# Block products with attention rows of two pairs on chip, and GpSimd's low parts in the output projection moved to VectorE

## What was changed

The attention rows of a round get a second pair of places (`places[0]`, which held `x` tiles, and `places[4]`, the third row of `w_stage`), so the rows of two rounds can be on chip; `x` tiles get three places in another rotation, and are loaded two tiles ahead instead of four. In the output projection, GpSimd's subtractions (two low parts of attention tiles, eight of sums of `Wo`, three of attention rows) are made by VectorE, and the orders of VectorE, ScalarE and the DMA queue are new. The arithmetic is the same.

```diff
-        x_slots = [keep["z"][:, p, :] for p in range(2)] + [keep["w_stage"][:, p, :] for p in range(2)]
+        places = [keep["z"][:, p, :] for p in range(2)] + [keep["w_stage"][:, p, :] for p in range(3)]
+        att_places = [att_raw[:, 0, :], att_raw[:, 1, :], places[0], places[4]]
...
+        def x_place(n):
+            if n < PLAIN:
+                return (0, 1, 4, 1)[n]
+            return 2 if n % 2 == 0 else (3, 1)[(n - PLAIN) // 2 % 2]
 
         def x_tile(n):
 
-            return x_slots[x_slot(n)]
+            return places[x_place(n)]
 
         def wait_x(engine, n):
 
-            engine.wait_ge(x_in[x_slot(n)], 16 * sum(x_slot(i) == x_slot(n) for i in range(n + 1)))
+            engine.wait_ge(x_in[x_place(n)], 16 * sum(x_place(i) == x_place(n) for i in range(n + 1)))
+
+        def att_place(n):
+
+            return n % 2 + 2 * (n >= PLAIN and (n - PLAIN) // 2 % 2 == 1)
+
+        def wait_att(engine, n):
+
+            engine.wait_ge(att_in[att_place(n)], 16 * sum(att_place(i) == att_place(n) for i in range(n + 1)))
...
+                if n >= PLAIN + 4:
+                    q = (n - PLAIN) // 2 - 2
+                    sp.wait_ge(att_sums, 4 * (q + 1))
                     wait_row_low(sp, q, (2, 3)[n % 2])
+                elif n >= PLAIN + 2:
+                    sp.wait_ge(y_out[0], 16 * (n - PLAIN - 1))
+                elif n >= PLAIN:
+                    sp.wait_ge(att_split_dve, n - PLAIN + 1)
                 elif n >= 2:
                     sp.wait_ge(att_split, n - 1)
                 tok = slice((n % QT) * P, (n % QT + 1) * P)
-                sp.dma_start(att_raw[:, n % 2, :].rearrange("p (h n) -> p h n", h=PAIRS), att_view[half, b][:, :, tok])\
-                  .then_inc(att_in[n % 2], 16)
+                sp.dma_start(att_places[att_place(n)].rearrange("p (h n) -> p h n", h=PAIRS), att_view[half, b][:, :, tok])\
+                  .then_inc(att_in[att_place(n)], 16)
...
-                if n in (PLAIN, PLAIN + 1):
-                    sp.wait_ge(sum_low_dve, 2 * QT)
-                    sp.wait_ge(sum_low_pool, 2 * QT)
+                if n == 2:
+                    wait_wo(sp, 5)
+                elif n == 3:
+                    sp.wait_ge(y_out[1], 16)
+                elif n in (PLAIN, PLAIN + 1):
+                    sp.wait_ge(sum_low_dve, 4 * QT)
+                elif n >= PLAIN + 2 and n % 2 == 0:
+                    sp.wait_ge(y_out[0], 16 * (n // 2))
                 elif n >= PLAIN + 2:
-                    sp.wait_ge(y_out[n % 2], 16 * (n // 2 - 1))
-                elif n >= 2:
-                    sp.wait_ge(y_out[n % 2], 16 * (n // 2))
-                sp.dma_start(x_tile(n), io["x"][tile_rows(n), :]).then_inc(x_in[x_slot(n)], 16)
+                    sp.wait_ge(y_out[1], 16 * (n // 2 - 1))
+                sp.dma_start(x_tile(n), io["x"][tile_rows(n), :]).then_inc(x_in[x_place(n)], 16)
...
             load_att(4)
+            load_x(2)
             load_rows(2)
             load_att(5)
-            load_x(2)
+            load_att(6)
             load_rows(3)
             store_y(1)
             load_z(3)
             load_x(3)
             store_y(2)
             load_z(4)
-            load_att(6)
             load_att(7)
             load_x(4)
             load_x(5)
             store_y(3)
             load_z(5)
-            load_x(6)
-            load_x(7)
+            load_att(8)
+            load_att(9)
...
             for n in range(PLAIN, TILES - 2, 2):
                 store_y(n)
-                if n + 2 < TILES:
-                    load_z(n + 2)
-                if n + 4 < TILES:
-                    load_att(n + 4)
+                load_z(n + 2)
                 store_y(n + 1)
-                if n + 4 < TILES:
-                    load_att(n + 5)
-                if n + 2 < TILES:
-                    load_z(n + 3)
-                if n + 4 < TILES:
-                    load_x(n + 4)
-                    load_x(n + 5)
+                load_z(n + 3)
+                load_x(n + 2)
+                load_x(n + 3)
+                if n + 6 < TILES:
+                    load_att(n + 6)
+                    load_att(n + 7)
...
                 for k in range(QT):
                     if k_ok is not None:
-                        pe.wait_ge(k_ok, 2 * k + 1)
+                        pe.wait_ge(k_ok, 4 * k + 1)
...
-            sums_high(0)
+            sums_high(0, 0)
+            sums_high(0, 1)
             silu(1, 1)
             att_hi(3, 1)
-            sums_high(1)
+            sums_high(1, 0)
+            sums_high(1, 1)
             silu(2, 0)
             op_hi(0, A11)
             op_hi(0, A12)
+            sums_high(2, 0)
+            sums_high(2, 1)
             op_hi(0, A22)
-            sums_high(2)
             op_hi(0, S1)
             op_hi(0, S2)
-            sums_high(3)
+            sums_high(3, 0)
+            part_copy(0, 0)
+            sums_high(3, 1)
             op_hi(0, S4)
+            part_copy(0, 2)
             op_hi(0, S3)
             silu(3, 1)
             for q in range(ROUNDS_W):
                 n = PLAIN + 2 * q
                 more = q + 1 < ROUNDS_W
-                part_copy(q, 0)
-                part_copy(q, 2)
+                if q >= 1:
+                    part_copy(q, 0)
+                    if more:
+                        op_hi(q + 1, A11)
+                    part_copy(q, 2)
+                    if more:
+                        op_hi(q + 1, S1)
                 part_copy(q, 1)
-                silu(n, 0)
-                if more:
+                if q == 0:
                     op_hi(q + 1, A11)
                     op_hi(q + 1, S1)
+                if more:
+                    op_hi(q + 1, S2)
+                silu(n, 0)
+                if more:
+                    op_hi(q + 1, S4)
                 silu(n + 1, 1)
                 if more:
-                    for op in (S2, S4, S3, A12, A22):
+                    for op in (S3, A12, A22):
...
+            def att_lo(n, p):
+                dve.wait_ge(att_high, n + 1)
+                dve.tensor_tensor(w_lo[p][:].rearrange("p k n -> p (k n)"), att_raw[:, p, :],
+                                  raw(w_hi[p][:]).rearrange("p k n -> p (k n)"), ALU.subtract).then_inc(att_split_dve, 1)
+
+            def sums_low(k, pair):
+
+                for count, (t, half, o) in enumerate((((T1, 0, 1), (T2, 1, 1)), ((T3, 0, 0), (T4, 1, 0)))[pair]):
+                    dve.wait_ge(wo_sum_high, 4 * k + 2 * pair + count + 1)
                     dve.tensor_tensor(wo_sum[t][PLO][:, k, :], wo_rows[k % 2][:, half, o * HALF:(o + 1) * HALF],
                                       raw(wo_sum[t][PHI][:, k, :]), ALU.subtract).then_inc(sum_low_dve, 1)
...
             gate(0, 0)
-            sums_low(0)
+            att_lo(2, 0)
+            for part in range(2):
+                sums_low(0, part)
+            att_lo(3, 1)
             for part in range(2):
                 sums(1, part)
-            sums_low(1)
+            for part in range(2):
+                sums_low(1, part)
             gate(1, 1)
             for part in range(2):
                 sums(2, part)
-            sums_low(2)
+            for part in range(2):
+                sums_low(2, part)
             gate(2, 0)
+            row_low(0, A11)
+            row_low(0, A12)
+            row_low(0, A22)
             row_sums(0, 0)
             sums(3, 0)
             op_low(0, S1)
             op_low(0, S2)
-            sums_low(3)
+            sums_low(3, 0)
             sums(3, 1)
             row_sums(0, 1)
             op_low(0, S4)
+            sums_low(3, 1)
             op_low(0, S3)
             gate(3, 1)
             for q in range(ROUNDS_W):
                 more = q + 1 < ROUNDS_W
-                if more:
+                if q == 0:
+                    block_sum(q, 1)
                     row_sums(q + 1, 0)
+                    block_sum(q, 2)
                     row_sums(q + 1, 1)
-                    row_low(q + 1, A11)
-                    op_low(q + 1, S1)
-                block_sum(q, 1)
-                block_sum(q, 2)
-                if more:
-                    op_low(q + 1, S2)
-                block_out(q, 1, 0, 1, False)
+                    for op in (A11, S1, S2, S4):
+                        row_low(q + 1, op) if op == A11 else op_low(q + 1, op)
+                    block_out(q, 1, 0, 1, False)
+                else:
+                    if more:
+                        row_sums(q + 1, 0)
+                        row_sums(q + 1, 1)
+                        row_low(q + 1, A11)
+                        op_low(q + 1, S1)
+                        op_low(q + 1, S2)
+                    block_sum(q, 1)
+                    if more:
+                        op_low(q + 1, S4)
+                    block_out(q, 1, 0, 1, False)
+                    block_sum(q, 2)
+                if more:
+                    op_low(q + 1, S3)
                 block_out(q, 2, 1, 1, False)
...
```

(126 more changed lines are left out.)

## The computation

```python
x = L0_attn_hidden_states            # (4, 512, 1024), float32
xn = _layernorm(x, axis=-1)
# attention: 16 heads of 64, rotary embedding, causal softmax
q = (xn @ Wq).reshape(b, s, 16, 64); k = ...; v = ...
out = einsum('bhqk,bhkd->bhqd', softmax(causal(q k^T / 8)), v).reshape(b, s, 1024)
s = out @ Wo                         # the output projection, 2048 x 1024 x 1024
z = (xn * in_scale) @ sign(weight).T * out_scale + bias    # a routed sign layer
x = x + s * silu(z)
```

## The kernel as it stood

| | before |
|---|---|
| median of 3 runs | 1169.35 us (1168.21 to 1170.07) |
| the profiled execution | 1168.12 us, span 1166.3 us |
| TensorE matmuls busy | 1123.5 us (96%) |
| VectorE busy | 800.5 us (69%) |
| ScalarE busy | 641.3 us (55%) |
| GpSimd busy | 410.2 us (35%) |
| DMA | 116.30 MB, mean 100 GB/s |

### Profiler output for the unedited kernel

One profiled execution on the slowest core, in us unless ns is written; L12 is line 12 of the kernel. 1 busy time (PEld: TensorE's weight loads), 2 busy tenths in 40 slices (PEclk: granted clock), 3 DMA queues, 4 the chain that ended last, 5 costly groups with the idle time before them and its releaser, 6 DMA issues.

```text
span 1166.3 us, 17770 instructions
## 1 busy us (share of the span) xinstructions
PE 1123.5 (96%) x5620; PEld 935.2 (80%) x5620; DVE 800.5 (69%) x1848; ACT 641.3 (55%) x1350; POOL 410.2 (35%) x253
## 2 busy tenths in 40 slices
PE   5899999999999999999999999999999999998988
PEld 4577777788888888888888888888888887876766
DVE  6757741477767777677676776767767778896556
ACT  6645543266655666556665566656665567542332
POOL 0434537343342433425334252342523533620000
PEclk9899999999999999999999999999999999998999
DMA  9425132220202202022350220202202035764663
GB/s 369 190 90 235 55 91 109 73 64 10 63 9 72 63 9 63 9 72 63 148 211 9 72 63 9 63 9 72 63 9 63 14 114 215 238 222 152 200 219 114
DMA packets 88719, 116.30 MB, mean 100 GB/s; under 512 B 3568, under 2 KB 69104, under 8 KB 87664
## 3 DMA queue, kind: packets, MB, share of 16 engines
q1 hardware_dynamic: 88688, 115.91, 29.6%
HBM read 82.35 MB, written 33.55 MB: 99 GB/s over the span
## 4 chain that ended last, share of the span: by engine, by line
PE 76%; DVE 12%; DMA 4%; issue 3%; ACT 2%; POOL 1%; SPq 0%; DVEq 0%; ACTq 0%; POOLq 0%
PE at_proj L44 15%; PE at_proj L46 15%; PE at_proj L45 15%; PE at_out L1121 7%; PE ff_z_ps L287 6%; PE at_pt L1108 6%; PE at_score L1090 3%; PE at_score L1091 3%; DMA rope_table<-att_store 3%; POOL ff_xs_lo L679 1%; PE at_proj L1075 1%; DVE w_lo L1643 1%; DVE xs_full L600 1%; DVE at_wo_sum_lo L1617 1%; PE ff_tr L219 1%
## 5 line engine op out<-in xcount | busy, mean ns | idle before, releaser
L44 PE MATMUL at_proj<-xn_hi,w_hi 128*128 128x512 f32 x824 | 333.6, 405 | 1.6 <-POOL w_lo L1773 0.8
L46 PE MATMUL at_proj<-xn_hi,w_lo 128*128 128x512 f32 x824 | 322.8, 392 | 0.0
L45 PE MATMUL at_proj<-xn_lo,w_hi 128*128 128x512 f32 x824 | 321.3, 390 | 0.0
L1757 POOL TENSOR_TENSOR at_turning<-at_turning,rope_table 128x512 f32<-128x512 f32 x64 | 83.0, 1297 | 289.3 <-DVE at_turning L1482 289.3
L46 PEld LDWEIGHTS at_proj<-xn_hi,w_lo 128*128 128x128 f32 x824 | 154.6, 188 | 34.5
L44 PEld LDWEIGHTS at_proj<-xn_hi,w_hi 128*128 128x128 f32 x824 | 154.9, 188 | 29.2 <-issue 1.2
L45 PEld LDWEIGHTS at_proj<-xn_lo,w_hi 128*128 128x128 f32 x824 | 155.3, 188 | 27.5
L1295 ACT ACTIVATE at_prob<-at_score,at_neg_max 128x512 f32<-128x512 f32 (+3 forms) x256 | 133.3, 525 | 71.2 <-DVE at_neg_max L1510 70.8
L1765 POOL TENSOR_TENSOR w_lo<-w_stage,w_hi 128x1024 fp32r<-128x1024 f32 x45 | 114.5, 2560 | 162.7 <-ACT w_hi L1257 162.7
L1304 ACT ACTIVATE at_pt_hi<-at_pt 128x512 fp32r<-128x512 f32 (+1 forms) x192 | 94.0, 524 | 99.9 <-PE at_pt L1108 99.1
L1527 DVE TENSOR_TENSOR at_pt_lo<-at_pt,at_pt_hi 128x512 fp32r<-128x512 f32 (+1 forms) x192 | 112.0, 597 | 42.2 <-ACT at_pt_hi L1304 41.2
(11 more groups left out here) (214 smaller groups left out, 1990.3 us busy)
## 6 DMA issues: line engine op xcount, KB each, us to landing
z_store<-z SPq DMA_DIRECT2D x16, 512.0 KB, 2.8
w_stage<-in_L_attn_Wq_dram SPq DMA_DIRECT2D x16, 512.0 KB, 3.8
w_stage<-in_L_attn_Wk_dram SPq DMA_DIRECT2D x16, 512.0 KB, 5.1
w_stage<-in_L_attn_Wv_dram SPq DMA_DIRECT2D x16, 512.0 KB, 6.1
att_store<-at_att_t SPq DMA_DIRECT2D x32, 256.0 KB, 2.0
rope_table<-att_store SPq DMA_DIRECT2D x16, 512.0 KB, 6.9
at_turning<-z_store SPq DMA_DIRECT2D x16, 512.0 KB, 6.0
w_stage<-_attn_hidden_states_dram SPq DMA_DIRECT2D x13, 512.0 KB, 6.3
```

The costliest lines, as they stand in the source:

```text
L44: pe.matmul(out, sh, mh, start=first, stop=False, skip_group_check=reopened)
L45: pe.matmul(out, sh, ml, start=False, stop=False, skip_group_check=reopened)
L46: return pe.matmul(out, sl, mh, start=False, stop=final, skip_group_check=reopened)
L1757: pool.tensor_tensor(swapped[c][:], swapped[c][:], rope[:, 2 * c + 1, :], ALU.mult).then_inc(rot_a, 1)
```

## Measured

Change in run time: -1.8%.

The changed kernel took 1148.49 us (median of 4 runs, 1147.22 to 1150.51) against 1169.38 us before (median of 4 runs; the forecast started from the 1169.35 us of three): a ratio of 0.9824, with a 95% interval of 0.9807 to 0.9841. The profiled execution took 1148.47 us, with a span of 1146.7 us.

The account below looks back on a forecast made before the run. The prediction took TensorE to set the end in the output projection: 1169.35 us less 13.5 of waits and 3 of clock gives 1152.9, plus 1.5 for waits that stay or arise gives 1154.4 us, range 1150 to 1163 us.

Parts of the forecast that it names:

- the late rows: Output projection rounds: rows loaded only when their single pair of places is free delay VectorE's block sums; 10.8 us of TensorE waits.
- The fixed order: Output projection: VectorE sums the next round's attention rows before the block sums TensorE awaits, part of the 10.8 us waits.
- The first round's copy: First round of the output projection: TensorE's 2.7 us wait for ScalarE's copy goes by making that copy earlier.
- GpSimd's part: Just before and in the first round: 13 subtractions add 9.6 us to VectorE, all given back as GpSimd stops stretching its instructions.
- strongest way to a slower kernel: Every round: later x loads hold up VectorE's block sums, wait grows 1 us per round, about 1175 us; slower had chance 0.07.
- The clock term: Block products: after a wait the granted clock was 0.66 over 10 us; about 3 us to be regained.
- the allowance: Added to the forecast sum: 1.5 us for waits that stay or arise.
- The listed waits: TensorE's waits in the block products, mostly for VectorE's block sums: 13.5 us in all, expected to go.

## Looking back

### Why the prediction was right in its direction and too small in its size

**The main cause.** The prediction said that VectorE's block sums came late because VectorE, in its fixed order, stood waiting for the next round's attention rows, which could be loaded only when their single pair of places was free. With only the places and loads of the change made (all orders and GpSimd's work as before) the kernel took 1152.3 us: 17 of the 20.9 us, and 14.9 of the 19.2 us that the block products gained from their first matmul to their last. All waits of TensorE in the rounds behind the first were gone, and the granted clock there was 1.00. So the late rows are the main cause. The kernel before shows them in VectorE's timeline and then in TensorE's:

```profile
1065.74 0.69 DVE L1632 TENSOR_TENSOR at_sum_b<-rope_table 128x512 f32<-128x512 f32 x1 [8.43 <-DMA rope_table<-att_store]
...
1071.14 0.76 PE L44 MATMUL at_proj<-at_wo_sum_hi,at_a 128*128 128x512 f32 x1 [3.94 <-DVE at_partial L1655]
```

Behind it is a loop. With one pair of places, loading the rows (8.1 to 9.1 us), VectorE's work until its last read of them and the issue of the next load took 22.7 to 23.7 us a round in the kernel before, where TensorE needs 19.0 us for a round (84 matmuls of 0.2267 us).

**The fixed order, the smaller part of the reason.** The prediction named VectorE's order and the single pair in one breath. With the two block sums moved ahead of the rows, and nothing else, the kernel took 1165.6 us, only 3.6 us less: the loop was still 21.7 to 22.5 us, and TensorE waited for the next round's first low part and for a copy instead, 9.7 us against 10.8 us for block sums before. So this order does not open the loop, and with the rows early the old order of the rounds left no gap in them. No run tried an order that puts every read of the rows ahead of the block sums and outputs, so that no order would do is not shown. The new orders need the early rows, too: in the changed kernel with the rows loaded one round later the time was 1186.1 us, as ScalarE stood 12.1 us at rows with a copy for TensorE behind them.

**The first round's copy, right.** The 2.7 us wait was to go by copying earlier, and it is gone. The changed kernel with the old loops over the rounds kept a wait of 1.9 us there, and its block products took 2.2 us more (its time of 1152.5 us is 4.0 us above the changed kernel's, but 1.7 us of that arose ahead of all that was edited). With the places and loads alone the wait of 2.7 us stayed, with about 1.5 us of half clock behind it. In the kernel before, moving the copy as well as the block sums brought 3.3 us more than the block sums alone.

**GpSimd's part costs nothing on VectorE, right.** 9.6 us of work were to be added and given back. With the 13 subtractions back on GpSimd the changed kernel took 1149.5 us, within 1 us of its time without them, and TensorE waited in neither. VectorE went through the same stretch in 37.7 us with GpSimd at work and in 36.2 us without, doing 13 more subtractions. So moving them is no part of the gain. The Trainium skill's page "SBUF — State Buffer", section "Who interferes with whom", says that a VectorE instruction with two inputs in on-chip memory contends with a GpSimd instruction that reads it. The trace agrees that they contend: a pair of such subtractions took 3.47 us beside GpSimd and 1.28 us alone.

**x loaded only two tiles ahead.** The prediction's strongest way to a slower kernel was that `x` would reach VectorE late in every round. The trace of the changed kernel shows how near it was, in the line of VectorE's timeline of the second round:

```profile
1060.94 0.69 DVE L1700 TENSOR_TENSOR w_stage<-w_stage,at_turning 128x512 f32<-128x512 f32 x1 [0.29 <-DMA w_stage<-_attn_hidden_states_dram]
```

VectorE waited 0.29 us for `x` there, in no other round, and TensorE not at all.

**The step that failed: the sizes in the sum.** The forecast gain was 15.0 us: 13.5 of waits, 3 of clock, less 1.5 for waits that would stay or arise. The block products, from their first matmul to their last, took 133.2 us before and 114.0 us now, so 19.2 us went there. The clock term and the allowance were furthest off, 3 us where 4.6 us were lost and 1.5 us where nothing was:

- The clock was taken from one window. The kernel before has two stretches at half clock, each behind a wait of about 4 us (length, busy times of the five engine rows, granted clock, DMA):

```profile
1070.00:1077.00 7.00, 5.86 (x14) 4.64 (x15) 6.86 (x12) 0.56 (x2) 0.00 (x0) 0.53 0.01 2
1117.00:1123.00 6.00, 5.27 (x16) 4.22 (x17) 5.90 (x10) 0.63 (x1) 0.00 (x0) 0.72 0.00 1
```

  Where a matmul starts every 0.43 us there instead of every 0.2267 us, they lost 2.9 and 1.7 us: 4.6 us, not 3.
- The listed waits are idle time after a matmul's end. Counted from start to start beyond the 0.2267 us step, the same five gaps are 14.3 us, not 13.5, and restarting added 0.3 us.
- Nothing of the 1.5 us for remaining waits came about.
- The last 1.7 us of the miss are scatter between executions and no effect of the change. 0.4 us is an earlier start, which is there at 200 us already, ahead of everything that changed. And the gain was read in a profiled execution of 1168.12 us, 1.2 us below the median from which the sum began, while the changed kernel's profiled execution is at its median: the medians moved 20.9 us, the spans 19.6 us.

Together 1.6 + 1.1 + 1.5 + 0.4 + 1.3 = 5.9 us, the whole miss. Without the scatter the time would be about 1150.2 us, at the low end of the range of 1150 to 1163 us. That end was too near: the sum without the allowance gave 1152.9 us, and 1150 us left 2.9 us below it for a case with no waits at all, which is the case that came.

### What to carry to other kernels

Where a buffer is filled, read and filled again once per round, add up the loop (load, the work until its last read, the issue) and compare it with what the bounding engine needs per round. Here it was 22.7 us or more against 19.0 us, and a second buffer took the wait out of every round, while moving two block sums ahead of it only moved the wait. Before spending the place for a second buffer, look for work in the loop that does not touch the buffer (6 of VectorE's 12.5 us, in the kernel with the block sums moved): an order that puts it behind the last read may be enough, which no run here tried. Price each wait of TensorE from matmul start to matmul start, and look for half clock behind every wait, not behind the first alone.

### What the runs showed of the hardware that I had not expected

Waits of about the same length did and did not bring half clock. TensorE's wait of 2.66 us at 1037 us was followed by matmuls at the full step in the kernel before. With the block sums first the same wait was followed by about 3 us of matmuls at 0.43 us, and the granted clock was 0.50 from 1038 to 1041 us. With the places and loads alone a wait of 2.68 us at the same place was followed by such a stretch at once. With the block sums and the first copy moved, waits of 1.91 and 2.17 us had one too, while a wait of 1.92 us in the changed kernel with the old orders of the rounds had none, nor had any wait of 1.73 us or less. Each of these stretches cost 1.5 to 1.7 us. The waits of 3.94 and 4.38 us of the kernel before, and all four between 4.9 and 9.7 us with the rows one round later, had one. So in these runs a wait of 1.9 to 2.7 us had an uncertain price, nothing or about 1.6 us on top of itself; what decides it was not tested.
